# Layer 1 experts: alternating two-bank buffers, indices on ScalarE, the output operation moved

## What was changed

The three two-bank buffers are used in another order in odd tiles than in even ones (`up_place`), with a semaphore of its own for the first piece of the third product. The row indices are made by ScalarE instead of VectorE. On ScalarE the output operation of tile i - 2 stands ahead of the second silu instead of behind it. VectorE joins ahead of its first low part, and GpSimd scatters each half of a tile one place earlier in its order.

```diff
@@ -312,6 +312,10 @@
 
             return L0.tiles * L0.K + i * L1.units + p + 1
 
+        def up_place(v, p, w):
+
+            return (((0, 1), (2, 0), (1, 2)), ((0, 2), (1, 0), (2, 1)))[v % 2][p][w]
+
         def unit_lows(i, p):
 
             return L0.tiles * L0.K + i * L1.units + p + 1
@@ -621,11 +625,11 @@
                         pool.wait_ge(sem("hidden_low"), unit_lows(i - 1, 2))
                         low_wide(pool, i - 1, 2, "first").then_inc(sem("pool_low"), 1)
                     if not isinstance(i, int) or i >= 3:
-                        scatter(i - 3, (v - 3) % l.ring, 0)
+                        scatter(i - 3, (v - 3) % l.ring, 1)
                     pool.wait_ge(sem("hidden_low"), unit_lows(i, 0))
                     low_wide(pool, i, 0, "second").then_inc(sem("pool_low"), 1)
-                    if not isinstance(i, int) or i >= 3:
-                        scatter(i - 3, (v - 3) % l.ring, 1)
+                    if not isinstance(i, int) or i >= 2:
+                        scatter(i - 2, (v - 2) % l.ring, 0)
 
                 one = tile if l is L0 else wide_tile
                 for v in range(l.ring):
@@ -638,8 +642,7 @@
                 if l is L1:
                     pool.wait_ge(sem("hidden_low"), unit_lows(l.tiles - 1, 2))
                     low_wide(pool, l.tiles - 1, 2, "first").then_inc(sem("pool_low"), 1)
-                    for part in range(parts):
-                        scatter(l.tiles - 3, (l.tiles - 3) % l.ring, part)
+                    scatter(l.tiles - 3, (l.tiles - 3) % l.ring, 1)
                     scatter(l.tiles - 2, (l.tiles - 2) % l.ring, 0)
                 for part in range(1, parts):
                     scatter(l.tiles - 2, (l.tiles - 2) % l.ring, part)
@@ -893,8 +896,6 @@
             def wide_experts():
                 l = L1
                 t = l.tag
-                places = {(0, 0): 0, (0, 1): 1, (1, 0): 2, (1, 1): 0, (2, 0): 1, (2, 1): 2}
-
                 def chunks(p, w):
 
                     if p < 2:
@@ -906,7 +907,9 @@
                     if (p, w) == (0, 0):
                         pe.wait_ge(sem(f"{t}_loaded{v}"), loads(l, i, v))
                         after(pe, "hidden", unit_event(i, -2))
-                    elif p == 0 or (p, w) == (1, 0):
+                    elif (p, w) == (0, 1):
+                        after(pe, "hidden_first", i)
+                    elif (p, w) == (1, 0):
                         pe.wait_ge(sem("hidden"), unit_event(i, -1))
                     elif (p, w) == (2, 0):
                         pe.wait_ge(sem("hidden"), unit_event(i, 0))
@@ -914,7 +917,7 @@
                         pe.wait_ge(sem("silu"), unit_event(i, p - 1))
                     for h, n in enumerate(chunks(p, w)):
                         for part in range(2):
-                            m = pe.matmul(duo[places[p, w]][:, h * l.S:(h + 1) * l.S],
+                            m = pe.matmul(duo[up_place(v, p, w)][:, h * l.S:(h + 1) * l.S],
                                           WSTK[:, bass.ds(e * l.stk + (2 * n + part) * P, P)],
                                           XSW[v], start=(part == 0), stop=(part == 1))
                     m.then_inc(sem(f"up{w}"), 1)
@@ -1286,13 +1289,20 @@
                     b = (v * l.units + p) % 2
                     act.wait_ge(sem("up0"), unit_event(i, p))
                     after(act, "hidden", unit_event(i, p - 2))
-                    act.activation(SILW[b], duo[(0, 2, 1)[p]], ACT.Silu, scale=SCL[:, 11:12]).then_inc(sem("silu"), 1)
+                    act.activation(SILW[b], duo[up_place(v, p, 0)], ACT.Silu, scale=SCL[:, 11:12]).then_inc(sem("silu"), 1)
 
                 def high(i, v, p):
 
                     act.wait_ge(sem("hidden"), unit_event(i, p))
                     after(act, "down_step", unit_event(i - 1, p))
                     act.activation(HHW[p], HIDW[p], ACT.Copy).then_inc(sem("hidden_high"), 1)
+
+                def route_words(i, v):
+
+                    act.wait_ge(sem(f"{t}_loaded{v}"), loads(l, i, v))
+                    after(act, f"{t}_scattered{v}", (i - v) * (16 // l.ring) * l.QS)
+                    act.activation(DI[t][v], IDS[:, v * l.QS:(v + 1) * l.QS], ACT.Copy, bias=float(TRASH), scale=-1.0)\
+                        .then_inc(sem("route_taken"), 1)
 
                 def output(i, v):
 
@@ -1304,10 +1314,11 @@
                     silu(i, v, 0)
                     if not isinstance(i, int) or i >= 1:
                         high(i - 1, (v - 1) % l.ring, 2)
+                    if not isinstance(i, int) or i >= 2:
+                        output(i - 2, (v - 2) % l.ring)
                     silu(i, v, 1)
                     high(i, v, 0)
-                    if not isinstance(i, int) or i >= 2:
-                        output(i - 2, (v - 2) % l.ring)
+                    route_words(i, v)
                     silu(i, v, 2)
                     high(i, v, 1)
 
@@ -1859,13 +1870,6 @@
                 l = L1
                 t = l.tag
 
-                def route_words(i, v):
-
-                    dve.wait_ge(sem(f"{t}_loaded{v}"), loads(l, i, v))
-                    after(dve, f"{t}_scattered{v}", (i - v) * (16 // l.ring) * l.QS)
-                    dve.tensor_scalar(DI[t][v], IDS[:, v * l.QS:(v + 1) * l.QS], -1.0, float(TRASH), ALU.mult, ALU.add)\
-                        .then_inc(sem("route_taken"), 1)
-
                 def join(i, v):
 
                     dve.wait_ge(sem("y_high"), tile_event(l, i + 1))
@@ -1880,15 +1884,15 @@
                         dve.wait_ge(sem("hidden_low"), unit_lows(i - 1, p))
                         if p != 1:
                             dve.wait_ge(sem("pool_low"), pool_lows(i - 1, p))
-                    src = duo[(1, 0, 2)[p]]
+                    src = duo[up_place(v, p, 1)]
                     if p < 2:
                         dve.scalar_tensor_tensor(HIDW[p], src, SCL[:, 12:13], SILW[b], ALU.mult, ALU.mult)\
                             .then_inc(sem("hidden"), 1)
                     else:
                         dve.scalar_tensor_tensor(HIDW[p][:, 0:l.S], src[:, 0:l.S], SCL[:, 12:13], SILW[b][:, 0:l.S],
-                                                 ALU.mult, ALU.mult)
+                                                 ALU.mult, ALU.mult).then_inc(sem("hidden_first"), 1)
                         rows, cols = slice(l.gap, l.gap + l.tail), slice(l.S, 2 * l.S)
-                        dve.scalar_tensor_tensor(HIDW[p][rows, cols], duo[1][rows, cols], SCL[rows, 12:13],
+                        dve.scalar_tensor_tensor(HIDW[p][rows, cols], duo[up_place(v, p, 0)][rows, cols], SCL[rows, 12:13],
                                                  SILW[b][0:l.tail, cols], ALU.mult, ALU.mult).then_inc(sem("hidden"), 1)
 
                 def low(i, p):
@@ -1898,11 +1902,10 @@
                     hidden(i, v, 0)
                     if not isinstance(i, int) or i >= 1:
                         low(i - 1, 2)
-                    route_words(i, v)
                     hidden(i, v, 1)
-                    low(i, 0)
                     if not isinstance(i, int) or i >= 2:
                         join(i - 2, (v - 2) % l.ring)
+                    low(i, 0)
                     hidden(i, v, 2)
                     low(i, 1)
 
```

## The computation

```python
topk_probs, topk_idx = jax.lax.top_k(probs, TOP_K)
topk_probs = topk_probs / (jnp.sum(topk_probs, axis=-1, keepdims=True) + 1e-09)
onehot = jax.nn.one_hot(topk_idx, N_EXPERTS, dtype=flat.dtype)
gates = jnp.einsum('nk,nke->ne', topk_probs, onehot)
h1 = jnp.einsum('nc,ehc->neh', flat, w1)
h3 = jnp.einsum('nc,ehc->neh', flat, w3)
h = jax.nn.silu(h1) * h3
y = jnp.einsum('neh,ech->nec', h, w2)
out = jnp.einsum('ne,nec->nc', gates, y)
```

## Baseline

| what | value |
|---|---|
| median of 3 runs | 1635.45 us (1632.19 to 1635.62) |
| profiled execution, its own time | 1637.71 us |
| its span in the profile | 1635.9 us |
| TensorE busy | 971.4 us, 59% |
| VectorE busy | 963.1 us, 59% |
| ScalarE busy | 707.0 us, 43% |
| GpSimd busy | 1063.2 us, 65% |
| L1891, first and last start | 1106.5 and 1575.1 us, 56 times |

### Profiler output for the unedited kernel

How to read it: one execution, slowest core, us unless ns; L and a number is a source line. 1 busy time by engine, 2 the same in 40 slices (tenths; PEclk the granted TensorE clock), 3 DMA queues, 4 the chain that set the end, 5 groups by cost and what they waited for, 6 DMA issues and landing times.

```text
span 1635.9 us, 27681 instructions
## 1 busy us (share of the span) xinstructions
PE 971.4 (59%) x6672; PEld 616.6 (38%) x6673; DVE 963.1 (59%) x1773; ACT 707.0 (43%) x1093; POOL 1063.2 (65%) x1061
## 2 busy tenths in 40 slices
PE   6785343110267777737956413118888888888855
PEld 1343232010143333416544413105555555555534
DVE  5666756630254444427655536008888888888855
ACT  2231222030265555520122206217777777777740
POOL 5000777777577777775247778754777777777774
PEclk9797556555565555558955555559999999999988
DMA  4000000310122222205000061111122221222209
GB/s 88 4 0 0 22 26 26 74 46 26 39 71 64 64 63 63 64 19 158 0 16 27 25 147 35 46 33 32 48 50 53 56 56 48 53 54 55 57 16 236
DMA packets 178203, 84.41 MB, mean 52 GB/s; under 512 B 110671, under 2 KB 162956, under 8 KB 178157
## 3 DMA queue, kind: packets, MB, share of 16 engines
q1 hardware_dynamic: 150972, 57.43, 15.2%
q0 software_dynamic: 26944, 25.97, 5.1%
q10 hardware_dynamic: 240, 0.44, 0.1%
HBM read 30.07 MB, written 33.33 MB: 39 GB/s over the span
## 4 chain that ended last, share of the span: by engine, by line
POOL 29%; PE 26%; issue 23%; DVE 10%; DMA 5%; ACT 4%; SPq 2%; POOLq 1%; DVEq 0%; ACTq 0%
POOL rows_ffn L582 21%; PE bank L917 11%; POOL y_ffn L605 7%; PE bank L937 5%; PE bank L763 5%; DMA y_ffn<-A,DIS 3%; ACT B L1289 3%; DVE B L1891 2%; DVE B L1888 2%; SPq L510 1%; DMA B<-y_ffn 1%; ACT A L1295 1%; PE bank L682 1%; PE bank L688 1%; PE bank L1074 1%
## 5 line engine op out<-in xcount | busy, mean ns | idle before, releaser
L582 POOL DMA_INDIRECT rows_ffn<-ROWS,IDX x392 | 397.6, 1014 | 290.6 <-DVE IDX L1688 169.4
L605 POOL DMA_INDIRECT y_ffn<-A,DIS x450 | 459.4, 1021 | 137.1 <-issue 97.2
L917 PE MATMUL bank<-RINS,WSTK 128*128 128x512 f16 x1232 | 305.4, 382 | 129.4 <-DMA IDS<-rows_ffn 67.9
L1289 ACT ACTIVATE B<-bank,SCL 128x1024 f32<-128x1024 f32 x168 | 187.2, 1114 | 108.7 <-PE bank L917 101.9
L917 PEld LDWEIGHTS bank<-RINS,WSTK 128*128 x1232 | 113.9, 98 | 248.2 <-issue 160.8
L1885 DVE SCALAR_TENSOR_TENSOR B<-bank,SCL,B 128x1024 f32<-128x1024 f32 x112 | 143.7, 1283 | 100.5 <-ACT B L1289 91.5
L334 POOL TENSOR_TENSOR A<-B,A 128x512 f16<-128x512 f32 x112 | 130.8, 1168 | 81.0 <-DVE A L334 80.0
L1295 ACT ACTIVATE A<-B 128x1024 f16<-128x1024 f32 x168 | 176.0, 1048 | 1.9 <-DVE B L1885 0.9
L937 PEld LDWEIGHTS bank<-FB,A 128*128 128x128 f16 (+1 forms) x2464 | 152.2, 98 | 44.4 <-issue 8.4
L937 PE MATMUL bank<-FB,A 128*128 128x128 f16 (+1 forms) x2464 | 165.9, 220 | 4.4 <-POOL A L334 4.2
L334 DVE TENSOR_TENSOR A<-B,A 128x512 f16<-128x512 f32 x168 | 146.9, 874 | 3.5
(11 more groups left out here) (255 smaller groups left out, 1612.9 us busy)
## 6 DMA issues: line engine op xcount, KB each, us to landing
FB<-RES SPq DMA_DIRECT2D x56, 192.0 KB
RINS<-rows_ffn SPq DMA_DIRECT2D x113, 65.0 KB
y_ffn<-A,DIS POOLq DMA_INDIRECT x450, 2.2
rows_ffn<-ROWS,IDX POOLq DMA_INDIRECT x392, 2.2
A<-y_ffn SPq DMA_DIRECT2D x10, 512.0 KB, 7.4
B<-y_ffn SPq DMA_DIRECT2D x10, 512.0 KB, 7.4
FB<-RES SPq DMA_DIRECT2D x113, 33.5 KB
X<-in_x SPq DMA_DIRECT2D x8, 392.0 KB, 9.4
```

Source lines behind the costliest of these rows:

```text
L582: pool.indirect_dma_start(scr[t], bass.IndirectOffsetOnAxis(ap=IDX[:, k, n:n + 1], axis=0), ROWS[:, n, :], None).then_inc(sem(f"{t}_dispat ...
L605: pool.indirect_dma_start(ybuf[t], bass.IndirectOffsetOnAxis(ap=DI[t][v][:, q:q + 1], axis=0), YG[t][v][:, q, :], None, bounds_check=TOPK ...
L917: m = pe.matmul(duo[places[p, w]][:, h * l.S:(h + 1) * l.S], WSTK[:, bass.ds(e * l.stk + (2 * n + part) * P, P)], XSW[v], start=(part == 0 ...
L1289: act.activation(SILW[b], duo[(0, 2, 1)[p]], ACT.Silu, scale=SCL[:, 11:12]).then_inc(sem("silu"), 1)
```

## Timing with the edit

Faster: a run takes 1.3% less time than it did.

With the change the kernel takes 1612.4 us, median of 4 runs (1609.45 to 1614.87); before it 1634.91 us, median of 4 (1632.19 to 1635.62). The ratio is 0.9865, with a 95% interval of 0.9844 to 0.9885: 22.5 us faster, where 37 us were forecast. The execution in the profile is the fastest of the four, 1609.45 us with a span of 1607.7 us; the one before took 1637.71 us, so the two profiles lie 28 us apart and not 22.5.

What follows compares the result with a forecast made beforehand. It took a loop between engines, 8.40 us a tile, as the bound; minus 0.77 gives 7.63, with 7.8 expected because other engines lie close. Saving 0.65 to 0.7 us over 56 tiles, some 37 us: 1598 us, between 1586 and 1620.

Steps and rivals of the forecast that it cites:

- The chain before and its opening: Layer-1 experts: the next tile's second up projection starts one piece earlier, taking 0.77 us off the 8.40 us chain, leaving 7.63.
- The size of the gain: Layer-1 experts: 7.8 us a tile expected, a saving of 0.65 to 0.7 us; 56 tiles give some 37 us.
- The term that was mis-sized: GpSimd in the layer-1 experts: 6.5 us busy plus 0.8 us of issue gaps a tile, below the new 7.63 us chain.
- The index operation: Moved from VectorE, where it costs 0.36 us a tile including scatter waits, to ScalarE: about 0.2 us there, in slack.
- The join ahead of the low part: On VectorE, the join goes ahead of the low part that GpSimd waits for, which comes 0.48 us later.
- the way to the slower side: Early join and ScalarE's waits before two silus close a longer GpSimd loop: 8.6 us a tile, about 1640 us; slower 0.04.
- The loop over GpSimd that it feared: Longer loop closed by the early join and ScalarE's output and index waits, costing more than the 0.77 us gained.
- The clock and the rest: The clock is granted in full in the layer-1 experts, and nothing outside that stage changes.

## Review

### Why the prediction was right in direction and too large

**The main cause.** The kernel took 1612.4 us after 1634.91. The second up projection of a tile no longer waits for both pieces of the third product, and VectorE no longer waits for scatters to land before it makes the indices; either gain alone is cut short by what the other removes. With only the alternating buffers the kernel took 1626.4 us, with only the moves of the index, output, join and scatter operations 1629.05, beside 1635.82 before. The gain stopped at 22.5 us because at 8.06 us a tile GpSimd is occupied without a gap (four scatters at 1.179 us, two low parts at 1.185, 0.97 of issue gaps), one scatter a tile being stalled 0.8 us by a low part of VectorE (the subtraction that gives the float16 rest of a product), and because a loop over two tiles through the same two low parts is as long. Which of the four moves brings how much was not separated. One thing is shown: with the buffers and all moves but the join's, 1626.5 us, there is no gain over the buffers alone.

**The chain before and its opening: right.** The prediction said that a projection waits for the second piece of the third product, 0.77 us in a chain of 8.40 us a tile, and that without this wait the chain is 7.63 us. With the buffer order put back, the rest of the change gave 8.41 us a tile, and TensorE waited 1.03 us a tile for that piece; with the change it waits 0.26 us. The 7.63 us were measured too: with only the buffers changed every second tile takes 7.63 us, and with the change and one scatter moved behind GpSimd's second low part six tiles in a row take 7.63 to 7.66.

**The size of the gain: the step that failed.** The prediction put the saving at 0.65 to 0.7 us a tile, with 7.8 us a tile after the change; measured were 8.06 us where it had been 8.52, 0.46 us. (Its 7.8 is 0.6 below the 8.40 of its chain and 0.72 below the mean tile of 8.52.) The term that was mis-sized is GpSimd. It was costed at 6.5 us busy and 0.8 us of gaps, from a kernel in which 11 of 165 scatters lasted over 1.4 us; that sum of 7.3 us was then held to lie below the new chain. After the change 43 of 174 last that long, one in each tile, and the same work costs 8.06 us.

**Why the stall became regular.** It came with the moved operations, not with the shorter tile: with the moves alone 42 of 167 scatters lasted over 1.4 us in tiles of 8.41 us, with the buffers alone 21 of 168 in tiles of 8.38. In the new order the scatter behind GpSimd's second low part is issued 0.72 us after VectorE's long low part began, in nearly every tile. Cutting that low part in two, the same work, took nearly all long stalls away (1 of 172; the scatter then takes 1.26 us), yet the kernel stayed at 1611.21 us: a loop over two tiles, through GpSimd's two low parts and the scatters between them, is 16.11 us long. That loop is read from one trace. With one of those scatters moved behind the low part as well, the tile fell to 7.92 us and the kernel to 1603.6; with the scatter moved and the low part whole, it rose to 8.21 and 1622.01.

**The collision itself.** In the eight traces, between 1150 and 1500 us, 536 scatters are issued while VectorE subtracts in a low part (at least 0.03 us behind its start and 0.10 us ahead of its end): all of them end 0.84 to 0.88 us after that operation. The other 821 take 0.97 to 1.00 us. VectorE's long low part takes 1.23 us clear of GpSimd's low part and 1.64 us when it starts inside it. The Trainium skill, page "SBUF — State Buffer", section "Who interferes with whom", says that a VectorE instruction with two SBUF inputs contends with a GpSimd instruction that reads SBUF, and that issue order decides who blocks. The trace agrees for the low parts, 1.64 us where 1.23 us are needed. The same section of the Trainium skill reports a probe in which an operation on two tensors did not stall a DMA issued by GpSimd, and infers why; for these scatters, whose indices lie in SBUF, the 536 differ, and the measurement decides. That it is the read of the indices that waits was not tried.

**The index operation: right in cost, wrong in weight.** It was forecast at about 0.2 us on ScalarE, in slack, and took 0.193 us there with no idle time ahead of it. But the prediction let its wait on VectorE count for little. With only the buffers changed that wait is 1.30 to 1.38 us in every second tile, such a tile takes 9.0 us and the others 7.63, and the kernel gained 9.4 us instead of 22.5.

**The join ahead of the low part: wrong in sign.** The prediction counted it as 0.48 us of delay for GpSimd, and as the core of the way to the slower side. With the join put back behind the low part the kernel took 1626.5 us, 14 us more: the join, which does not collide, separates the low part from the scatter; without it a second scatter stalls in three tiles of four (70 of 166 over 1.4 us). The loop over GpSimd that it feared does exist, at 16.11 us for two tiles, but lies no higher than GpSimd's own occupancy.

**The clock and the rest.** The granted clock in the stage is 1.00 before and after from 1200 us on, as forecast. Nothing outside the stage was to change; 2.8 us of the 28.2 us between the two profiles lie there, and two executions cannot say whether the change made them.

### What to carry to other kernels

Before a loop is shortened, add up each other engine's work for a tile with the durations that it will have in the new phase, not with its mean: an operation whose duration has two values in the trace (here 0.98 and 1.8 to 1.9 us) is priced at the long one until the order of the issues says otherwise. Read the tiles one by one as well: a mean of 8.38 us was made of tiles of 7.63 and 9.0 us, and 8.21 us of a quick start and a slow rest. Where two waits of nearly the same length alternate as the last one, neither change alone shows its worth; measure them together before one is dropped. And the place of a small operation can be worth more than its duration, if it keeps two others apart that collide.

### What the runs showed of the hardware

- An indirect DMA of GpSimd with its indices in SBUF takes 0.97 to 1.00 us in 821 cases of eight traces. Issued while VectorE subtracts one SBUF tensor from another it ends 0.84 to 0.88 us after that operation, in 536 cases of 536: 1.79 us in nearly every tile after the change, 1.94 us in the tile shown of before. Issued within 0.02 us of that operation's start it is not held up (19 cases).
- VectorE's subtraction of 128x1024 from SBUF takes 1.23 us clear of GpSimd's, 1.64 us when it starts 0.63 us into GpSimd's own subtraction, and 2.11 us when it starts 0.15 us into it; both times it ends 1.08 to 1.09 us after GpSimd's.
- These collisions lock in: after the change 42 of 43 tiles between 1150 and 1500 us have the same one, where before a scatter over 1.4 us came in 11 of 41. The switch can come with a single late scatter: with one scatter behind GpSimd's second low part, tiles of 7.63 us became tiles of 7.98 to 8.71 us and stayed so.
